# Load order in the setup, and one-hot comparisons of four tiles in one operation

**Trace summary.** One profiled execution on the slowest core, in us unless ns is written; L12 is line 12 of the kernel. 1 busy time (PEld: TensorE's weight loads), 2 busy tenths in 40 slices (PEclk: granted clock), 3 DMA queues, 4 the chain that ended last, 5 costly groups with the idle time before them and its releaser, 6 DMA issues. The chain is left out here.

```text
span 2087.7 us, 29284 instructions
## 1 busy us (share of the span) xinstructions
PE 1817.5 (87%) x9983; PEld 1278.8 (61%) x9984; DVE 1216.3 (58%) x2733; ACT 752.0 (36%) x1777; POOL 106.6 (5%) x98
## 2 busy tenths in 40 slices
PE   1799888999578999989499999999988986999996
PEld 1334333556256787877286666666653446999996
DVE  7688864666466676766776666666653315333331
ACT  1255513444114443444153443344422312323231
POOL 0000000000000000000000000000000000333332
PEclk7899989999669999999799999999999986999998
DMA  6000000000605121211100000000007013122222
GB/s 156 31 1 1 1 7 18 1 1 1 181 0 184 41 61 31 69 32 30 43 1 1 1 1 1 1 0 1 1 1 282 0 52 121 28 35 35 33 32 63
DMA packets 51270, 82.52 MB, mean 40 GB/s; under 512 B 4161, under 2 KB 31047, under 8 KB 50838
## 3 DMA queue, kind: packets, MB, share of 16 engines
q1 hardware_dynamic: 43154, 70.82, 11.3%
q0 software_dynamic: 7488, 10.23, 3.1%
q10 hardware_dynamic: 532, 0.25, 0.1%
HBM read 71.34 MB, written 12.04 MB: 40 GB/s over the span
## 5 line engine op out<-in xcount | busy, mean ns | idle before, releaser
L1129 PE MATMUL bank<-tail_parts 128*128 128x512 f32 x2592 | 625.5, 400 | 48.4 <-DVE tail_parts L1536 17.2
L1129 PEld LDWEIGHTS bank<-tail_parts 128*128 128x128 f32 x2592 | 489.5, 192 | 164.3 <-issue 47.4
L1120 ACT ACTIVATE tail_parts<-arena 128x512 fp32r<-128x512 f32 (+1 forms) x241 | 125.4, 554 | 178.3 <-DVE arena L1551 139.4
L2458 ACT ACTIVATE arena<-bank,arena 128x128 f32<-128x128 f32 x312 | 89.3, 369 | 207.8 <-PE bank L2431 107.0
L2431 PE MATMUL bank<-arena,tail_experts 128*128 128x128 f32 x1248 | 145.7, 275 | 0.0
L2431 PEld LDWEIGHTS bank<-arena,tail_experts 128*128 128x128 f32 x1248 | 142.5, 192 | 0.1
L1753 PE MATMUL bank<-arena 128*128 128x512 f32 x256 | 123.5, 608 | 8.6 <-DVE arena L1898 8.6
L1827 ACT ACTIVATE arena<-bank 32x128 f32<-32x128 f32 x256 | 68.8, 269 | 162.3 <-PE bank L1779 157.6
L2482 DVE COPY tail_experts<-arena 128x2048 f32 x39 | 47.9, 1228 | 107.2 <-PE bank L2431 107.2
L1813 ACT ACTIVATE arena<-bank,arena 128x512 f32<-128x512 f32 x128 | 87.8, 689 | 59.1 <-PE bank L1129 54.2
L399 PE MATMUL bank<-arena 128*64 128x384 f32 x512 | 99.2, 508 | 5.1 <-ACT arena L404 5.1
(11 more groups left out here) (325 smaller groups left out, 2617.1 us busy)
## 6 DMA issues: line engine op xcount, KB each, us to landing
arena<-router_weights SPq DMA_DIRECT2D x32, 512.0 KB, 4.9
arena<-in_L_ffn_W_dram SPq DMA_DIRECT2D x16, 512.0 KB, 12.9
arena<-in_L_ffn_W_dram SPq DMA_DIRECT2D x8, 1024.0 KB, 13.0
arena<-in_L_cond_qkv_w_dram SPq DMA_DIRECT2D x1, 6144.0 KB, 24.2
arena<-in_x_dram SPq DMA_DIRECT2D x2, 1024.0 KB, 11.0
arena<-in_L_ffn_w_gate_up_dram SPq DMA_DIRECT2D x1, 2048.0 KB, 18.9
arena<-in_L_ffn_we_dram SPq DMA_DIRECT2D x1, 2048.0 KB, 10.6
tail_experts<-in_L_cond_ffn_w_dram SPq DMA_DIRECT2D x2, 1024.0 KB, 6.4
```

The costliest lines, as they stand in the source:

```text
L1120: return nc.scalar.activation(high, x, ACT.Copy) if by_act else nc.vector.tensor_copy(high, x)
L1129: last = nc.tensor.matmul(to, w(a, k), x(b, k), start=start and k == 0 and i == 0, stop=stop and k == chunks - 1 and i == 2)
L2458: nc.scalar.activation(to[:, a, :], of[:, a * P:(a + 1) * P], ACT.Gelu, bias=m.biasB[:, bass.ds(e * HC + (at + a), 1)]).then_inc(out, 1)
```

**Timings so far.**

- time, median of 3 runs: 2085.06 us (2083.39 to 2088.31)
- profiled execution: 2089.43 us, its span 2087.7 us
- TensorE, VectorE, ScalarE busy: 87%, 58%, 36% of the span
- 0 to 24 us: DMA share, rate: 0.99, 248 GB/s
- 31 to 53 us: TensorE, VectorE busy; granted clock; DMA share: 3.38, 20.72 us; 0.50; 0.06
- 1743 to 1751 us: TensorE, VectorE busy; granted clock: 6.79, 6.44 us; 0.50
- tokens: from issue to landing: 11.0 us
- one comparison of 128 x 128 (line 2306): 286 ns, x32

**Reference program.**

```python
# layer 0: ternary weights, scaled by the mean of their absolute values
scale = jnp.clip(jnp.mean(jnp.abs(w)), EPS, None)
wq = jnp.clip(jnp.round(w / scale), -1.0, 1.0) * scale
# layer 1: weights through a four-bit format, a scale for each block of 64
scalers_1 = jnp.max(jnp.abs(blocks), axis=1)
scaler_mean = scalers_1.mean()
...
idx = jnp.argmin(jnp.abs(scaled[:, None] - NF4), axis=-1)
# layer 3: the best 2 of 8 experts for each of 2048 tokens
topv, topi = jax.lax.top_k(gate_weights, TOPK)
...
comb = jnp.sum(jax.nn.one_hot(topi, NE, dtype=x.dtype) * topv[..., None], axis=-2)
out = jnp.einsum('nbsd,bsn->bsd', eo, comb)
```

**Modification.** In the setup, SyncE issues the four-bit weights (three transfers of 352 KB) ahead of the two weights of the first feed-forward (2 MB and 1 MB) instead of behind them, and ScalarE copies its four token banks before it forms the absolute sums instead of after. In `phase_send3`, one VectorE operation compares four tiles at once, into one of two buffers of four tiles, where there was one operation for each tile and a ring of five single buffers; TensorE waits once for each four tiles.

```diff
--- before.py
+++ after.py
@@ -178,9 +178,9 @@
             for tt in range(SUB):
                 sp.dma_start(m.xtok[tt * B:(tt + 1) * B, :, :],
                              w.x.rearrange("b (i s) d -> s b i d", s=SUB)[tt]).then_inc(ld_x, 16)
+            nf4_load(sp)
             sp.dma_start(wg, w.L0_ffn_w_gate_up.rearrange("(a p) d -> p a d", p=P)).then_inc(ld_w, 16)
             sp.dma_start(wd, w.L0_ffn_w_down.rearrange("(a p) d -> p a d", p=P)).then_inc(ld_w, 16)
-            nf4_load(sp)
             w_ih = w.L0_cond_W_ih.rearrange("(k p) n -> p k n", p=P)
             sp.dma_start(m.wih[0][:, :, 0:D], w_ih[:, :, 2 * D:]).then_inc(ld_gru0, 16)
             sp.dma_start(m.wih[0][:, :, D:], w_ih[:, :, 0:2 * D]).then_inc(ld_gru0, 16)
@@ -205,15 +205,15 @@
             for row, v in ((BIAS_B["b1"], w.L3_ffn_b1), (BIAS_B["b2"], w.L3_ffn_b2)):
                 act.dma_start(rowsB[row:row + 32, :], v.rearrange("e (m p) -> (e m) p", p=P)).then_inc(ld_bias, 16)
 
+            for j in range(1, 8, 2):
+                act.wait_ge(xt_done, j + 1)
+                nc.scalar.activation(x0T[:, j // NT, (j % NT) * TILE:(j % NT + 1) * TILE], bank[j][:, :],
+                                     ACT.Copy).then_inc(xt_copied, 1)
+
             act.wait_ge(ld_w, 32)
             for j, (v, _) in enumerate(wnorm):
                 wait(act, absd, j)
                 nc.scalar.activation(rounded[:, 0:v.shape[1]], v, ACT.Abs, accum_out=absum[:, j:j + 1]).then_inc(absd, 1)
-
-            for j in range(1, 8, 2):
-                act.wait_ge(xt_done, j + 1)
-                nc.scalar.activation(x0T[:, j // NT, (j % NT) * TILE:(j % NT + 1) * TILE], bank[j][:, :],
-                                     ACT.Copy).then_inc(xt_copied, 1)
 
         @block.gpsimd
         def _(pool):
@@ -2100,8 +2100,8 @@
     assert c.place[0] <= M3_W3
     c = carver(m.arena, TAIL_AT + E3 * BIAS3 // 2)
     ytok = [c(D) for _ in range(NSUB)]
-    HOT = 5
-    hot = [c(P) for _ in range(HOT)]
+    HOT = 4
+    hot = [c(HOT, P) for _ in range(2)]
     counts = SLOT_TILES + P + NSUB + 1
     count_int = c(counts).bitcast(I32)
     count = c(counts)
@@ -2191,8 +2191,8 @@
             for n in range(TOP3 * NSUB):
                 j, i = n // NSUB, n % NSUB
                 pe.wait_ge(s.marked, j + 1)
-                pe.wait_ge(s.hot, n + 1)
-                nc.tensor.matmul(listed[:, 0:2 * SLOT_TILES], hot[n % HOT], marked[j][:, i].rearrange("p a t -> p (a t)"),
+                pe.wait_ge(s.hot, n // HOT + 1)
+                nc.tensor.matmul(listed[:, 0:2 * SLOT_TILES], hot[n // HOT % 2][:, n % HOT, :], marked[j][:, i].rearrange("p a t -> p (a t)"),
                                  start=n == 0, stop=n == TOP3 * NSUB - 1).then_inc(s.listed, 1)
 
         @block.scalar
@@ -2300,10 +2300,11 @@
                 v.tensor_tensor(marked[j][:, :, 1, :], marked[j][:, :, 0, :], by_tile(share[:, j, :]), ALU.mult).then_inc(s.share, 1)
                 dve.wait_ge(s.share, j + 1)
                 v.tensor_tensor(marked[j][:, :, 0, :], marked[j][:, :, 0, :], by_tile(token), ALU.mult).then_inc(s.marked, 1)
-                for i in range(NSUB):
-                    n = j * NSUB + i
-                    wait(dve, s.listed, n - HOT + 1)
-                    v.tensor_scalar(hot[n % HOT], spot, place[:, j, i:i + 1], None, ALU.is_equal).then_inc(s.hot, 1)
+                for i in range(0, NSUB, HOT):
+                    n = (j * NSUB + i) // HOT
+                    wait(dve, s.listed, (n - 1) * HOT)
+                    v.tensor_tensor(hot[n % 2], spot.unsqueeze(1).to_broadcast([P, HOT, P]),
+                                    place[:, j, i:i + HOT].unsqueeze(2).to_broadcast([P, HOT, P]), ALU.is_equal).then_inc(s.hot, 1)
             dve.wait_ge(s.listed, TOP3 * NSUB)
             v.tensor_scalar(empty, listed[:, 0:SLOT_TILES], 0.5, beyond, ALU.is_lt, ALU.mult).then_inc(s.step, 1)
             done += 1
```

**Estimate beforehand.** It took VectorE as the setup's chain, idle 6.62 us for the four-bit weights, and TensorE as pacing each half of the listing. Sum: 2085.1 - 6.6 - 0.2 = 2078.3 us, range 2075.0 to 2082.0.

**Effect.** About level: a run takes 0.25% less time than it did.

| | before | after |
|---|---|---|
| median, 14 runs each | 2084.78 us (2080.97 to 2089.26) | 2080.35 us (2073.74 to 2083.11) |
| ratio, after to before | | 0.9975, 95% interval 0.9965 to 0.9985 |
| span of the profiled execution | 2087.7 us | 2075.9 us |
| first product of layer 0 | 68.27 us | 61.15 us |
| mean granted clock | 0.93 | 0.933 |

The kernel became faster by a quarter of a per cent: 5.2 us by the ratio (0.0025 x 2085), 3.1 to 7.3 by its interval. The two spans differ by 11.8 us, which is more than the times give the change: 7.1 us of it are there when layer 0 starts, 4.2 more come between there and the attention of the last layer, where the two kernels are the same (984.9 us against 989.1), and 0.4 behind that.

The account below looks back on a forecast made before the run.

Parts of the forecast that it names:

- the listing: In the four-tile comparisons: TensorE starts each half 0.4 us later, VectorE's next masks begin 0.6 us sooner, net 0.2 us less.
- both terms of the sum: 6.6 us less from VectorE's wait in the setup and 0.2 us less from the four-tile comparisons.
- That the whole wait goes: Setup: four-bit weights land near 21 us, before VectorE is free at 24.05, so its 6.6 us idle time goes.
- The small rival: Setup: the four-bit weights land late because transfers of one queue overlap, a smaller miss; no size or chance given.
- That nothing is lost on the absolute sums: Setup: first feed-forward weights land near 30 us, ScalarE's sums end near 36, VectorE asks only at about 46; no loss.
- That ScalarE's copies must come first: Setup: TensorE's totals wait for all eight token copies; with ScalarE's put before its sums, they end near 23 us.
- Everything behind shifts with it: Behind the setup: everything shifts by 6.6 us.
- The rival, that the shift makes the clock drop in one more stretch: Some 20 us more of TensorE's products at 0.50 clock: 10 to 12 us back, near 2090 us; slower had 0.04.

**Why the prediction was right, and where it was off.**

The forecast was 2078.3 us, a gain of 6.8: 6.6 from the setup, 0.2 from the listing (the products that make the lists of rows for the experts). Measured were 2080.35 us and 5.2 us (3.1 to 7.3) in the first comparison, 10.4 us (7.5 to 13.4) when the change was run again. The mechanism came as forecast; both terms of the sum came out too large in the traces, 6.0 us for 6.6 and 0.07 for 0.2.

**The main cause.** VectorE is the chain of the setup, and it stood idle for 5.6 to 6.6 us (three traces with the old order of loads) until the four-bit weights landed; their transfers were issued only at 15.13 us, behind 3 MB of other weights. With them first and ScalarE's token copies first, the wait is gone (VectorE's first reduction over them started at 23.58 us instead of 30.68), and layer 0 started at 61.15 us instead of 68.27. With the setup's part alone the kernel took 2078.92 us against 2085.5, 5.8 us less; with the comparisons' part alone 2087.0, no difference.

**That the whole wait goes.** Right. The forecast put the landing near 21 us, before VectorE is free; in the trace VectorE passes from its token copies to the reduction, which needs all three transfers, without a wait. The landing itself shows in no row, only that it was not later than 23.58 us. The small rival, that these weights land late because the transfers of one queue overlap, did not come about in any of five traces with the new order. The size was taken from one trace, and that is the term that was off. VectorE's start on the four-bit weights was at 30.68, 30.12 and 29.82 us in the three traces with the old order of loads, 30.2 on average, and at 23.58, 23.95, 24.44, 24.53 and 24.61 in five with the new one, 24.2 on average: about 6.0 us, not 6.6 and not the 7.1 of the first pair.

**That nothing is lost on the absolute sums.** Right, with the numbers near: the first feed-forward's weights were there at 29.16 us (forecast near 30), the sums ended at 34.91 (36). TensorE, the first to need them, took them up at 43.27, and VectorE its first operation behind that at 45.28 (forecast: about 46).

**That ScalarE's copies must come first.** Right. They ended at 22.54 us (forecast near 23). With the loads moved alone and ScalarE in the old order, the first total of the four-bit scales waited until 36.90 us, VectorE stood still for 8.47 us, layer 0 started at 70.08 us and the kernel took 2089.25 us, slower by 2.1 to 8.3 us. With ScalarE's order changed alone it took 2084.93, no difference. Neither move gains anything by itself.

**The listing.** The mechanism was right and the sum a little too large. Forecast: TensorE starts each half 0.4 us later, the next masks come 0.6 us sooner, 0.2 us gained in all. Measured: 0.41 later (0.83 against 0.42 behind the first comparison), the masks 5.15 us behind the first comparison instead of 5.62, so 0.47 sooner, and 15.51 us for the listing instead of 15.58: 0.07 gained. TensorE paced both versions at 7.09 us for 16 products, at a granted clock of 0.50 (1.2 GHz, the lower of its two levels) in both, so that faster comparisons had nothing to shorten but the joint between the halves. One operation on four tiles is cheaper than four on one, 0.69 us against 4 x 0.286, but by far less than three quarters. The Trainium skill, in VectorE: DVE Perf Modes, section "Mode 2×_2P — use both read ports for one tensor", says that an operation with one tensor and a scalar can use both read ports and runs twice as fast on fp32 as one with two tensors. The traces agree: the scalar form took 2.35 us for 4096 elements a partition and 0.286 for 128, 0.52 ns for each further element, the two-tensor form 0.80 us for 624 and 0.69 for 512, 1.0 ns for each.

**Everything behind shifts with it.** Right, as far as the spread lets one see. The rival, that the shift makes the clock drop in one more stretch and costs 10 to 12 us, did not come about in the medians. Nor is a fixed part of a shift taken up behind: with VectorE kept busy in the setup for 19.1 us more the time rose by 21.0 us against the changed kernel measured beside it, by 17.5 against its first runs, and by 19.0 against all executions with the new setup. What the forecast left out is how far single executions spread: those of the changed kernel lie between 2073.13 and 2083.11 us, and between layer 0's start and the attention of the last layer two traces of it differ by 5.3 us (984.9 and 990.2) with the same instructions. TensorE was busy for 848.7 us of it in the one and 854.9 in the other, and one stretch of 20 us was granted its full clock in the one and 0.88 of it in the other; that the clock makes the whole of the 5.3 us is likely and not shown. The Trainium skill, in TensorE: Matmul & The Clock Gate, section "What's actually happening", says that the number of products that run at the low clock before it rises differs between runs of one kernel. The traces agree: behind the pause at the end of the setup, the same first step of layer 0 took 5.21 us at a mean granted clock of 0.57 in one trace of the changed kernel and 5.88 us at 0.50 in the other.

**Open.** How much of the gain lies behind the setup. The two comparisons of the same kernel gave intervals that do not meet (3.1 to 7.3 and 7.5 to 13.4 us), and no run shows why; the second was taken on another chip than the runs with single parts of the change, the chip of the first is not on record, and whether the chip matters nothing here tests. All executions with the loads in the old order average 2085.6 us (73 of them), all with the loads and ScalarE's copies in the new order 2078.8 us (28): 6.8 us, 5.6 to 8.0 as an estimate from their spread. The traces put 6.0 us of it in the setup and 0.07 us in the listing. Behind the start of layer 0 the traces with the loads first were 1.7 us shorter on average up to the listing, which may be chance or a part of the gain. That the average of all executions meets the forecast 6.8 us so closely is luck, since the 6.6 us of its sum were the longest wait of three.

**What to carry to other kernels.**

When the engine that is the chain waits for a transfer that stands in a queue behind bytes that are needed later, order the queue by first use; but look first at what else that engine's partners do in order, since a late load moved further back can stop an engine that holds something needed early, as ScalarE's copies here. A wait read from one trace is one draw: three traces gave 5.6 to 6.6 us for the same wait. And joining operations of an engine that waits for a slower partner bought only what the joint between two bursts gave, 0.07 us here.

**What was not expected.**

- SyncE spent 11.43 us in issuing the one transfer of 1 MB (line 182) before, and 15.08 us (line 183) after. The DMA engines were busy for 0.94 and 0.93 of the first 15 us; that the issue waits for the transfers ahead of it is a reading that no run here tests. Whatever stood behind it in program order was not even issued before 15.13 us in the kernel before, and 20.68 us after; a transfer's place in the program decided its issue here as well as its landing.

```profile
5.55 15.08 SPq L183 DMA_DIRECT2D arena<-in_L_ffn_w_down_dram  x1
...
20.68 0.73 SPq L185 DMA_DIRECT2D arena<-in_L_cond_W_ih_dram  x1
```

- VectorE's start on the four-bit weights is now set by four bias loads of 9 KB that ScalarE issues: the last of them let line 298 begin at 9.29, 9.65, 10.15, 10.24 and 10.32 us in five traces with the four-bit loads first, and 14.3 us later, every time (23.58, 23.95, 24.44, 24.53, 24.61), came the first reduction over the four-bit weights. Where ScalarE's copies came first too, the spread passed straight to layer 0: 61.15, 62.00 and 62.09 us, 51.9 us behind line 298 in all three.
